# Two conditioned transformer blocks: last chunk's late stages by single tiles, normalising over three engines, and a new order

## The edit

- The output projection, its gate, the MLP's normalising and the MLP of the last chunk in layer 1 are done as two units of one tile (128 columns) each, with five stores in place of four.
- Each normalising is put on one of three engines: POOL (`ON_POOL`), ACT (`ON_ACT`, with a small product on POOL ahead) or VectorE (the rest).
- Which pair of head groups is turned is now set per chunk: in chunk 0 of layer 0 neither is (no `diag`, no `shifted` there), in chunk 0 of layer 1 it is pair 1. Layer 0 therefore needs two more weight windows (128 KB), which come with the last load of `w0`.
- The constants move from VectorE to POOL, one `memset` of `v_own` from VectorE to ACT; VectorE's statistics signal once per step and not once per tile.
- In layer 1, `pv` is written with the channel outermost, so `norm` reads PSUM in rows.
- `WARM` is empty: the 11 products of zeros are gone. The 8 at the start (`BUSY`) stay.
- All places in `PLACES` are new (the numbers are left out below).

```diff
-TURNED = ((0,), (0,))
-ON_PE = ()
+LAST = CHUNKS - 1
+LATE_SPLIT = True
+TURNED = (
+    (0, 1, 0), (0, 2, 0), (0, 3, 0), (1, 0, 1), (1, 1, 0), (1, 2, 0), (1, 3, 0),
+)
 ON_POOL = (
-    (0, 0, 1), (0, 1, 1), (0, 2, 1), (0, 3, 1), (1, 0, 1), (1, 1, 1), (1, 2, 1), (1, 3, 1),
+    (0, 0, 0), (0, 0, 1), (0, 3, 0), (1, 1, 0), (1, 1, 1),
+)
+ON_ACT = (
+    (1, 0, 1), (1, 3, 0), (1, 3, 1),
 )
...
-WARM = {
-    ('masked', 0, 0, 0): 5, ('turn_hat', 0, 2, 0): 2, ('turn_gate', 1, 2, 0): 4,
-}
+WARM = {}
...
+def unit(layer, chunk, is_late=True):
+    if LATE_SPLIT and layer and is_late and chunk >= LAST:
+        return LAST, chunk - LAST, 1
+    return chunk, 0, CT
...
+            def center(layer, c, part):
+                pool.wait_ge(neg_ready, nth("neg", layer, c, part))
+                pool.wait_ge(rstd_ready, nth("rstd", layer, c, part))
+                pool.tensor_tensor(of_tiles(mean_rstd, layer, c, part), of_tiles(mean_neg, layer, c, part),
+                                   of_tiles(rstd, layer, c, part), ALU.mult).then_inc(center_ready, 1)
...
+            act.activation(v_own[:, CHUNKS - 1].rearrange("p b t h w -> p (b t h w)").rearrange("p (n f) -> p n f", f=P),
+                           idle[:].unsqueeze(1).broadcast_to([P, SEQ_PER_TILE * CT * HEADS * VW // P, P]),
+                           ACT.Identity).then_inc(v_zeroed, 1)
+            def hat(layer, c, part):
+                act.wait_ge(center_ready, nth("center", layer, c, part))
+                buffer, first, count = unit(layer, c, part)
+                for t in range(first, first + count):
+                    last = act.activation(x_hat[:, buffer, t], x_tok[:, CT * buffer + t], ACT.Identity,
+                                          bias=mean_rstd[:, buffer, t:t + 1], scale=rstd[:, buffer, t:t + 1])
+                last.then_inc(act_hat_ready, 1)
...
             def gate(layer, c, part):
                 writer = ("ff2" if part else "proj", layer, c, 0)
                 dve.wait_ge(vec_ready, vec_nth(*writer))
-                dve.scalar_tensor_tensor(by_seq(gated[:, c]), by_seq(bank_of(*writer)[:, 0:CW]),
+                count = unit(layer, c)[2]
+                dve.scalar_tensor_tensor(by_seq(of_columns(gated, layer, c)), by_seq(bank_of(*writer)[:, 0:P * count]),
                                          column((B_FF2 if part else B_O)[layer]),
-                                         ada_of(layer, 3 * part + GATE, c), ALU.add,
+                                         ada_of(layer, 3 * part + GATE, c, True), ALU.add,
                                          ALU.mult).then_inc(dve_taken, 1)
...
             def pv(layer, c, _):
                 dst = free_bank("pv", layer, c)[:, 0:CT * HEADS * VW].rearrange(
-                    "p (t b h w) -> p t b h w", t=CT, b=SEQ_PER_TILE, w=VW)
+                    "p (w t b h) -> p t b h w" if layer else "p (t b h w) -> p t b h w", t=CT, b=SEQ_PER_TILE, w=VW)
...
             def ff1(layer, c, f):
                 dst = free_bank("ff1", layer, c, f)
-                pe.wait_ge(mod_ready, nth("shift", layer, c, 1))
+                wait_for_mod(pe, layer, c, 1)
                 at = W_FF1 + P * f
-                pe.matmul(dst[:, 0:CW], w[layer][:, at:at + P], x_mod[:, c],
+                pe.matmul(dst[:, 0:P * unit(layer, c)[2]], w[layer][:, at:at + P], of_columns(x_mod, layer, c),
                           start=True, stop=True).then_inc(lin_ready, 1)
```

More of the change, by code:

```diff
@@ L47 @@
 B_ADA = (BIAS0, BIAS0 + 6)
[L48 to L56, removed]
+B_FF1 = (BIAS0 + 12, BIAS0 + 16)
+B_QK = BIAS0 + 18
+ROW_BV0 = BIAS0 + 22
+B_O = (ROW_BV0 + HEADS, ROW_BV0 + HEADS + 1)
+B_FF2 = (ROW_BV0 + HEADS + 2, ROW_BV0 + HEADS + 3)
+VEC_COLS = ROW_BV0 + HEADS + 4
+W_ADA, W_QK, W_V = 0, 6 * P, 8 * P
@@ L57 @@
 W_O, W_FF1 = 9 * P, 10 * P
 W_FF2 = tuple(W_FF1 + f * P for f in FF)
-W_COLS = tuple(W_FF2[n] + FF[n] * P for n in range(2))
+W_MORE = tuple(W_FF2[n] + FF[n] * P for n in range(2))
 SHIFT, SCALE, GATE = 0, 1, 2
+HALF = P // 2
 PLACES = (
     {
[L69 to L115, removed]
-    },
-    {
[L118 to L158, removed]
-    },
-)
@@ new lines @@
+        "v": {0: (8.54, 12.22, 16.48, 24.59)},
+        "copy_v": {0: (10.54, 12.85, 17.11, 25.22)},
+        "move_v": {0: (10.96, 13.46, 17.53, 25.64)},
+        "scores": {0: (11.18, 13.86, 18.55, 23.12), 1: (10.78, 14.26, 19.68, 23.55)},
+        "max": {0: (12.12, 15.51, 19.29, 23.85), 1: (11.51, 16.14, 20.5, 25.49)},
+        "sub": {0: (13.34,), 1: (12.73, 17.01, 21.52, 26.83)},
+        "exp": {0: (14.09,), 1: (13.49, 17.91, 23.37, 27.57)},
+        "turn": {0: (14.9,), 1: (14.29, 18.59, 24.48, 29.9)},
@@ new lines @@
+        "pv": {0: (15.77, 21.04, 26.32, 31.01)},
+        "inv": {0: (16.75, 22.53, 27.44, 31.91)},
+        "norm": {0: (17.62, 22.93, 27.83, 32.31)},
+        "fold": {0: (18.1, 23.41, 28.31, 33.01)},
+        "proj": {0: (19.15, 24.15, 28.83, 33.71)},
+        "gate": {0: (20.1, 25.09, 29.5, 34.37), 1: (33.95, 40.03, 44.24, 49.75)},
+        "turn_gate": {0: (20.72, 25.7, 30.59, 35.05), 1: (34.82, 40.63, 45.11, 50.62)},
+        "res": {0: (21.17, 26.14, 31.04, 35.5), 1: (35.85, 41.08, 45.56, 51.07)},
@@ new lines @@
+        "diag": {0: (None, 16.33, 20.1, 24.79)},
+        "shifted": {0: (None, 17.57, 21.75, 27.03)},
+        "exp_turned": {0: (None, 18.69, 22.87, 28.15)},
+    },
+    {
+        "cond": {0: (25.03,), 1: (14.86,)},
+        "ada": {0: (29.32,), 1: (19.92,)},
+        "stat": {0: (36.6, 41.55, 46.8, 51.54), 1: (61.67, 67.83, 71.93, 72.94, 74.43)},
+        "aggr": {0: (37.14, 42.08, 47.33, 52.07), 1: (62.68, 68.55, 72.46, 73.4, 75.44)},
+        "rstd": {0: (38.06, 42.42, 47.67, 52.41), 1: (63.02, 68.89, 72.8, 73.68, 75.82)},
+        "hat": {0: (38.83, None, 48.44), 1: (None, None, 73.57, None, 76.64)},
+        "turn_hat": {0: (39.91, 44.44, 49.51, 54.73), 1: (65.21, 70.88, 74.25, 75.39, 77.07)},
+        "mod": {0: (40.43, 44.89, 50.15, 55.46), 1: (66.19, 71.33, 74.7, 76.42, 77.41)},
+        "shift": {0: (40.95, 45.41, 50.67, 55.98), 1: (66.71, 71.85, 75.22, 76.81, 77.8)},
+        "masked": {0: (41.8, 47.31, 53.49, 57.07)},
+        "mask": {0: (42.45, 47.96, 54.23, 57.72)},
+        "plain": {0: (44, 50.18, 51.96, 59.6)},
+        "copy": {0: (44.65, 51.64, 52.61, 60.97)},
+        "v": {0: (46.87, 49.74, 54.96, 60.04)},
+        "copy_v": {0: (47.5, 53.03, 56.63, 60.67)},
+        "move_v": {0: (47.92, 53.45, 57.05, 61.09)},
+        "scores": {0: (45.83, 52.49, 57.85, 62.59), 1: (45.43, 52.89, 56.47, 61.78)},
+        "max": {0: (47.47, 53.23, 58.59, 63.49), 1: (46.17, 53.86, 57.34, 62.82)},
+        "sub": {0: (48.96,), 1: (None, 54.59, 59.22, 64.54)},
+        "exp": {0: (51.06,), 1: (None, 56.05, 59.96, 65.28)},
+        "turn": {0: (52.42,), 1: (None, 56.73, 62.07, 66.53)},
+        "diag": {0: (None, 54.04, 59.4, 64.3), 1: (48.39,)},
+        "shifted": {0: (None, 55.49, 60.8, 65.55), 1: (50.94,)},
+        "exp_turned": {0: (None, 56.93, 61.91, 66.66), 1: (52.06,)},
+        "pv": {0: (54.02, 58.45, 63.53, 67.43)},
+        "inv": {0: (55.2, 60.23, 65.15, 68.29)},
+        "norm": {0: (55.8, 60.62, 65.83, 69.11)},
+        "fold": {0: (56.28, 61.33, 67.49, 69.59)},
+        "turn_rows": {0: (57.51, 63.19, 68.14, 70.11)},
+        "rows": {0: (57.96, 64.12, 68.69, 70.55)},
+        "proj": {0: (59.16, 64.77, 69.27, 71.11, 72.35)},
+        "gate": {0: (59.83, 65.43, 69.93, 71.67, 73.14), 1: (75.04, 75.6, 78.93, 79.89, 80.6)},
+        "turn_gate": {0: (60.48, 66.57, 70.51, 72.23, 73.58), 1: (75.62, 76.37, 79.65, 80.36, 81.04)},
+        "res": {0: (60.98, 67.14, 70.97, 72.6, 74.09), 1: (76.07, 76.91, 80.15, 80.86, 81.38)},
+        "neg": {0: (None, 42.37, None, 52.36), 1: (63.43, 69.47, None, 74.3)},
+        "center": {0: (None, None, None, 53.17), 1: (63.78, None, None, 74.55)},
+        "hat_act": {0: (None, None, None, 53.43), 1: (64.04, None, None, 74.81)},
+        "ff1": {0: (68.39, 72.59, 76.6, 77.28, 78.93), 1: (68.83, 73.03, 75.93, 77.52, 78.69)},
+        "gelu": {0: (70.33, 73.24, 77.25, 78.24, 79.41), 1: (70.72, 73.68, 76.58, 77.97, 79.14)},
+        "ff2": {0: (71.35, 74.48, 77.81, 79.17, 79.88)},
+        "hat_pool": {0: (None, 43.18), 1: (None, 69.72)},
+        "out": {0: (77.85, 77.37, 80.61, 81.19, 81.71)},
+    },
+)
@@ L203, in release @@
         return READER[kind], layer, chunk, 1 if kind == "ff2" else part
-    return "exp_turned" if part in TURNED[layer] else "exp" if step[1:] in ON_PE else "sub", layer, chunk, part
+    return "exp_turned" if step[1:] in TURNED else "sub", layer, chunk, part
 def homes(kinds, count):
@@ L226, in before, with keys_of, windows, bias_of @@
     return (layer - 1, chunk, 1) if layer else None
+def keys_of(kind, layer, chunk):
+    return tuple(int(kind == "masked") ^ ((layer, chunk, pair) in TURNED) for pair in range(PAIRS))
+def windows(layer):
+    found = []
+    for chunk in range(CHUNKS):
+        for kind in ("masked", "plain"):
```

(132 more changed lines are left out.)

218 lines of the change are left out of this document (131 added, 87 removed).

## The program it belongs to

```python
ada = silu(c) @ w_ada + b_ada            # six vectors per sequence
h = ln(x) * (1 + scale_msa) + shift_msa
q, k, v = h @ Wq, h @ Wk, h @ Wv         # + biases in the second block
A = softmax(scale * q k^T)               # per head, 32 x 32
x = x + gate_msa * ((A v) @ Wo + bo)
h2 = ln(x) * (1 + scale_mlp) + shift_mlp
x = x + gate_mlp * (gelu(h2 @ W1 + b1) @ W2 + b2)
```

## Baseline

| what | before |
|---|---|
| median of 3 runs (lowest, highest) | 91.46 us (90.3, 91.99) |
| profiled execution: its own time | 89.69 us |
| profiled execution: span | 87.9 us |
| granted TensorE clock, mean of the span | 0.994 |
| busy: TensorE (PE) | 80.9 us (92%) |
| busy: VectorE (DVE) | 69.2 us (79%) |
| busy: ScalarE (ACT) | 44.5 us (51%) |
| busy: GpSimd (POOL) | 38.6 us (44%) |
| chain that ended last | PE 80%, DVE 6%, DMA 3%, issue 3%, POOL 3%, ACT 2% |

### One profiled run, no edit

One profiled execution on the slowest core, in us unless ns is written; L12 is line 12 of the kernel. 1 busy time (PEld: TensorE's weight loads), 2 busy tenths in 40 slices (PEclk: granted clock), 3 DMA queues, 4 the chain that ended last, 5 costly groups with the idle time before them and its releaser, 6 DMA issues.

```text
span 87.9 us, 3550 instructions
## 1 busy us (share of the span) xinstructions
PE 80.9 (92%) x1462; PEld 61.6 (70%) x1462; DVE 69.2 (79%) x215; ACT 44.5 (51%) x94; POOL 38.6 (44%) x65
## 2 busy tenths in 40 slices
PE   5979799999989999999999999999999598999960
PEld 5958586785859578887887975786865284686730
DVE  5399987696998999769845978799999889767160
ACT  4300818974670594162594889396940470431600
POOL 7337456140466272439740451812409118687000
PEclk9999999999999999999999999999999999999997
DMA  1999611021211000000000020110111000000303
GB/s 23 348 309 310 250 34 40 12 58 34 58 24 34 17 7 0 0 0 7 0 4 0 0 57 18 30 45 17 45 50 41 0 7 4 0 0 7 109 11 119
DMA packets 3712, 4.68 MB, mean 53 GB/s; under 512 B 752, under 2 KB 3184, under 8 KB 3696
## 3 DMA queue, kind: packets, MB, share of 16 engines
q1 hardware_dynamic: 3552, 4.33, 15.7%
q10 hardware_dynamic: 144, 0.12, 0.4%
HBM read 2.74 MB, written 0.52 MB: 37 GB/s over the span
## 4 chain that ended last, share of the span: by engine, by line
PE 80%; DVE 6%; DMA 3%; issue 3%; POOL 3%; ACT 2%; DVEq 0%; POOLq 0%
PE work L793 13%; PE work L801 12%; PE slot L723 10%; PE slot L743 9%; PE work L696 9%; PE work L679 9%; PE work L761 6%; PE work L782 5%; PE work L706 4%; DMA x_tok<-x_dram 3%; PE work L673 3%; ACT masked_T L451 2%; DVE x_tok L629 1%; POOL x_hat L414 1%; DVE stats L533 1%
## 5 line engine op out<-in xcount | busy, mean ns | idle before, releaser
L484 ACT ACTIVATE hidden<-work,vec 128x256 f32<-128x256 f32 x24 | 10.8, 473 | 15.3 <-PE work L793 15.3
L407 POOL TENSOR_TENSOR rstd<-mean_var,half_neg 128x2 f32<-128x2 f32 x16 | 11.1, 699 | 14.0 <-DVE mean_var L538 13.7
L430 POOL TENSOR_TENSOR x_mod<-x_mod,ada 128x256 f32<-128x256 f32 x16 | 9.9, 616 | 14.0 <-DVE x_mod L555 14.0
L422 POOL TENSOR_TENSOR diag<-vec,row_max 128x512 f32<-128x512 f32 x8 | 8.4, 1049 | 12.8 <-DVE row_max L564 12.8
L793 PE MATMUL work<-x_mod,w 128*128 128x256 f32 x48 | 13.5, 393 | 0.1
L621 DVE SCALAR_TENSOR_TENSOR gated<-work,vec,ada 128x256 f32<-128x256 f32 x16 | 7.6, 478 | 5.0 <-PE work L801 4.4
L801 PE MATMUL work<-hidden,w 128*128 128x256 f32 x48 | 11.5, 380 | 0.0
L723 PE MATMUL slot<-masked_T,plain_T 32*32 32x128 f32 x512 | 10.7, 274 | 0.3 <-ACT probs_T L469 0.3
L451 ACT ACTIVATE masked_T<-work,vec 128x256 f32<-128x256 f32 x16 | 6.3, 489 | 8.9 <-PE work L696 8.9
L793 PEld LDWEIGHTS work<-x_mod,w 128*128 128x128 f32 x48 | 8.2, 189 | 2.2 <-issue 0.8
L743 PE MATMUL slot<-diag,one_quad 32*32 32x256 f32 x128 | 8.9, 381 | 0.9 <-issue 0.9
(11 more groups left out here) (60 smaller groups left out, 137.0 us busy)
## 6 DMA issues: line engine op xcount, KB each, us to landing
v_own<-v_tok SPq DMA_DIRECT2D x32, 36.0 KB, 2.3
w<-weights_dram SPq DMA_DIRECT2D x2, 384.0 KB, 5.1
w<-weights_dram SPq DMA_DIRECT2D x1, 576.0 KB, 6.0
x_tok<-x_dram SPq DMA_DIRECT2D x4, 128.0 KB, 3.4
out_dram<-x_tok SPq DMA_DIRECT2D x4, 128.0 KB, 2.1
w<-weights_dram SPq DMA_DIRECT2D x2, 192.0 KB, 5.1
w<-weights_dram SPq DMA_DIRECT2D x1, 320.0 KB, 6.8
vec<-vectors_dram ACTq DMA_DIRECT2D x1, 118.0 KB, 3.1
```

Source lines behind the costliest of these rows:

```text
L407: pool.tensor_tensor(rstd[:, c], mean_var[:, c, :, 1], half_neg[:], ALU.pow).then_inc(rstd_ready, 1)
L422: pool.tensor_tensor(diag[:, c, pair].rearrange("p (n q) -> p n q", q=SEQ), eye.unsqueeze(1).broadcast_to([P, PAIR * CT * HPG, SEQ]), row_ ...
L430: pool.tensor_tensor(by_seq(x_mod[:, c]), by_seq(x_mod[:, c]), ada_of(layer, 3 * part + SHIFT, c), ALU.add).then_inc(mod_ready, 1)
L484: act.activation(hidden[:, c, f], bank_of("ff1", layer, c, f)[:, 0:CW], GELU[layer], bias=column(B_FF1[layer] + f)).then_inc(act_taken, 1)
```

## Measured

The edit cost 1.6% of the run time.

The change made the kernel slower: 91.61 us (median of 12 runs) against 90.88 us (12 runs) for the kernel before on the same chip, a ratio of 1.016 with a 95% interval of 1.010 to 1.023.

A forecast was written before the change was run, and what follows sets the result against it. TensorE was taken to bound the kernel, busy in 92% of the span. Savings of 0.5 + 1.0 + 0.6 + 0.3 less 0.5 made 1.9 us, giving 89.5 us, range 87.0 to 91.6.

The forecast's parts named there:

- The drain: After the last product: gate, turn and residual of the last chunk take an estimated 0.8 us in place of 1.33, 0.5 saved.
- The handover: Last chunk's attention to MLP: first tile is normalised while the second is gated, POOL's normalising leaves the chain; 1.0 us saved.
- the shifted product: One of eight shifted products goes, 1.1 us of TensorE; in the starved opening, so 0.6 us counted as saved.
- the zeros: Dropped products of zeros hold 3.0 us of TensorE, mostly in time that would be idle; 0.3 us saved.
- split passes: Ten passes of 256 columns (0.22 us each) become twenty of 128 (0.14 us each): 0.5 us more.
- The strongest way to the other side: Without zeros TensorE idles in the handover, its clock falls, 5.01 us busy takes twice as long: 94.6 us; over 2% slower 0.14.

## Review

### Why the prediction was wrong

I had predicted 89.5 us, 1.9 us less than the 91.46 us known then; measured was 1.6% more than the kernel before. The main cause of the loss is where TensorE's instruction fetches fall. In the changed kernel the last 16 KB fetch runs from 86.34 to 87.79 us beside the last store, and the store's last packets land 1.3 us after the others: it is 3.43 us from the end of the last residual (the last addition to x) to the end of the span, 2.11 before. With 80 idle waits added to TensorE's stream and nothing else, the fetch lay at 82.1 to 83.5 us, this tail was 2.00 us, a pause of TensorE of 1.10 us in mid-kernel was gone as well, and the ratio to the kernel before went from 1.016 (1.010 to 1.023) to 0.989 (0.984 to 0.993); the two ratios are from two chips. On the second of them the changed kernel with three products of zeros, whose last fetch still lay beside a store, took 90.38 us, and with the waits alone 88.54. A second loss, of 1.2 us at most, is TensorE's lower clock in the opening.

The span's growth of 1.56 us adds up from the traces: +1.32 in the tail, +0.22 since TensorE's pause is 1.10 us and was 0.88, +0.03 up to the first mask on ScalarE (with which the attention begins), and about 0 in the rest, where the gain of the change and the cost of the lower clock nearly cancel. The measured median lies beside the upper end of the forecast range (91.6 us), but by losses that the sum didn't have.

**"The drain: 0.5 us saved."** The forecast took 0.5 us off the three steps after the last product. The mechanism was right: from last product to last residual it took 1.14 us in place of 1.52, 0.38 us less. The step that failed is that this time went straight to the end. The end is set by the store's last packet, and I took the store, which isn't in the sum, as fixed; it took 1.32 us more.

**"The handover 1.0, the shifted product 0.6, the zeros 0.3, less 0.5 for split passes."** With the drain that made 1.9 us. Measured from the first mask to the last residual, without pauses, the changed kernel takes 74.47 us where the clock is at its upper level. The kernel before takes 75.77, and 76.23 with the same waits and the same late opening: 1.3 to 1.8 us, most of the sum. The handover's 1.0 us rested in part on a wrong reading. It was half of two amounts, 1 us in which TensorE idles between 68 and 74 us and as much that products of zeros fill. But 0.88 of the 0.99 us idle there are a pause in the middle of a step that waits for no engine; it ended 1.49 us after an instruction fetch had landed, and the change moved such a pause to another place without removing it. In that window TensorE's idle time fell from 0.99 to 0.77 us, the zeros that filled 1.05 us are gone, and VectorE rose from 5.36 to 5.85 of 6 us. The windows hold different steps, so what the handover alone is worth stays open.

**"The products of zeros hold 3.0 us, mostly in time that would be idle: 0.3 us gained."** This term had the wrong sign. In the kernel before, the zeros in the opening kept the clock up: with nothing but its zeros left out, the clock was low for 10.2 us in the profiled run, and the median of four runs was 92.12 us against 90.06 (the fastest of the four took 90.04). In the changed kernel TensorE waited 0.82 us at about the time when zeros had run before (7.0 to 8.3 us), and the clock was at its lower level from 8.08 to 11.49 us. There a two-pass product of 256 columns took 1.05 us from start to end in place of some 0.7. Of this time 2.3 us lie after the first mask; TensorE was busy in all of them, so half the clock cost 1.2 us there at most. The traces differ by 1.3 us: 75.77 us to the last residual, less the pause, against 74.47 where no lower stretch came. Three products of zeros put into that wait did not hold the clock: it was low from 7.29 to 10.71 us, as TensorE had waited 0.71 us ahead of them too.

**"The strongest way to the other side: the clock falls in the handover, 94.6 us."** The right mechanism, the wrong place and size. In the handover the clock stayed at its upper level; it fell in the opening, and took some 1.2 us and not 5.

**What the forecast didn't have:** instruction fetches. The page before shows 12 packets of "instruction" on queue 8, and its chain of waits has 0.88 us of "issue" in the middle of a step. The Trainium skill, page "Runtime: NRT & Kernel Launch", section "Instruction fetch mechanics", says that instructions are refilled in 16 KiB blocks of 256 and that the cost of crossing a block is mostly hidden. The size agrees: twelve packets of 16 KB for some 3,000 instructions of TensorE, and the places of the pauses in its stream differ by 768, three times 256. The cost was not hidden everywhere: 1.32 us at the end, and pauses of 0.80 to 1.10 us in four of eight traces, each where TensorE came to such a place less than 0.5 us after the fetch had landed.

What stays open: what starts a fetch, and the last one above all. The kernel before without its zeros has 3,026 recorded instructions of TensorE, the changed one 3,025, but its last fetch came 1.5 us after the end. The cost of the clock is read from stretches of traces; no timed run isolates it, as the runs with zeros and waits had a late start of the clock.

### What to carry to other kernels

When a change adds or drops some dozens of instructions on an engine, it also moves that engine's fetches: compare where they lie against the last store and the dense steps, and try a few idle waits, before the change itself is judged. Before idle time is counted as starvation, look at what ended it: time that no semaphore ends isn't won by feeding the engine earlier. The end of a kernel is its last packet and not its last operation, so give a saving in the drain only what the store leaves of it. Filler products on TensorE may hold its clock: before they go, look at what the engine would do in that time, and price the next stretch at the lower level too.

### What the runs showed of the hardware

- A fetch of 16 KB took 0.9 to 1.6 us in the eight traces. Where one met a store, one in sixteen of the store's packets came only after it: 16 of the last 256 in the changed kernel, the last of them 1.3 us after the others, and 8 of 128 in the changed kernel with three products of zeros. In that second case the issue of the next store on SyncE also took 1.43 us in place of 0.33, and the end came 1.0 us later than without such a meeting (3.00 us after the last residual in place of 2.00).
- A pause of TensorE with the releaser "issue", in the middle of a step, ended 1.49, 1.49, 1.47 and 1.49 us after an instruction fetch had landed, in four traces of four kernels. They stand after its instructions 1,217, 1,985 and twice 2,753: 768 from one to the next. In all four TensorE came there less than 0.5 us after the landing.
- The clock's rise in the opening is not the same each time: it came at 3.9 to 4.8 us in five of the eight traces and at 11.0 to 12.8 us in three, all of them with waits between the zeros (a fourth with such waits rose at 4.7 us). In those three the clock column of the opening says 1.00, as the records begin only with the rise; the passes' own times show the lower level: eight passes of 128 columns took 1.87 us, where ten took 1.28 us in the kernel before.
